# Second attention of a transformer tower: maxima over tiles of two PSUM banks with two results each, scores in a ring of three single banks

## What was changed

The maxima get four banks as two tiles of two banks (one tile for each job, both heads in it), and one reduction writes both heads' results. The value products move to bank 4. The ring becomes three single banks (5 to 7): every score tile of one head and 512 queries is an entry of its own, with its own wait for the bank, its own signal and its own exponential; the rows of maxima and the spread reciprocals are split in two entries each. The products of V that are made beside the first maxima jobs rotate through three banks in place of four.

```diff
...
         def slot(k):
-            return PS[:, 4 + 2 * (k % 2):6 + 2 * (k % 2), :]
+            return PS[:, 5 + k % 3, :]
         def psum_of(u):
             return PA[:, (NP + u % 2) * S:(NP + 1 + u % 2) * S]
...
         RING = []
         for s_ in range(STEPS):
             if s_ == 0:
-                RING.append(("M", 0))
+                RING += [("M", 0, x) for x in range(2)]
             if s_ % KB == KB - 1 and s_ < STEPS - 1:
-                RING.append(("M", s_ // KB + 1))
-            RING += [("C", s_, 0), ("C", s_, 1)]
+                RING += [("M", s_ // KB + 1, x) for x in range(2)]
+            RING += [("C", s_, 2 * hh + e) for hh in range(2) for e in range(2)]
             if s_ in SCALE_AT:
-                RING.append(("S",) + SCALE_AT[s_])
-        RING.append(("S", 1, 1))
+                RING += [("S",) + SCALE_AT[s_] + (x,) for x in range(2)]
+        RING += [("S", 1, 1, x) for x in range(2)]
         RING_NO = {key: k for k, key in enumerate(RING)}
         SCALE_NO = {key[1:]: n for n, key in enumerate(key for key in RING if key[0] == "S")}
...
             for n in range(NPAIR):
                 if n + 3 < NPAIR:
-                    sp.wait_ge(ring_ready, RING_NO["C", KB * n + KB - 1, 1] + 1)
+                    sp.wait_ge(ring_ready, RING_NO["C", KB * n + KB - 1, 3] + 1)
                     load_pair(n + 3)
                 if n == 6:
                     sp.wait_ge(consts, 8 + 2)
                 store_pair(n)
-            sp.wait_ge(exp_done, 2 * STEPS)
+            sp.wait_ge(exp_done, 4 * STEPS)
             sp.wait_ge(pv2_done, STEPS)
             sp.dma_start(WF2[:, 0], a["wfc2"]).then_inc(wfc2_loaded, 16)
             for t in range(TB):
...
             for t in range(TB):
                 act.wait_ge(q2_ready, 16 + t + 1)
                 nc.scalar.activation(V2[:, t // KB, t % KB, :, 0:D2],
-                                     PS[:, 4 + t % 4, 0:C].rearrange("p (h d) -> p h d", h=H), ACT.Copy)\
+                                     PS[:, 5 + t % 3, 0:C].rearrange("p (h d) -> p h d", h=H), ACT.Copy)\
                     .then_inc(q2_high, 1)
             for i in range(4):
                 act.wait_ge(q2_stored[i], 96)
             def rows_of_maximum(n):
-                k = RING_NO["M", n]
-                act.wait_ge(ring_ready, k + 1)
-                for e in range(2):
-                    at = 64 * e + 32
-                    nc.scalar.activation(q2p(n)[at:at + 2, :].rearrange("p (x n) -> p x n", x=2), slot(k)[at:at + 2, :, :],
-                                         ACT.Copy).then_inc(m_written, 1)
+                for x in range(2):
+                    k = RING_NO["M", n, x]
+                    act.wait_ge(ring_ready, k + 1)
+                    for e in range(2):
+                        at = 64 * e + 32
+                        nc.scalar.activation(q2p(n)[at:at + 2, HALF * x:HALF * x + HALF], slot(k)[at:at + 2, :], ACT.Copy)\
+                            .then_inc(m_written, 1)
             def copy_o2(n):
                 act.wait_ge(pv2_done, KB * (n + 1))
                 if n >= 2:
                     g, before = group_of(n - 2)
                     act.wait_ge(o2_in[g][n % 2], 16 * 12 * (before + 1))
-                nc.scalar.activation(O2S[n % 2], PS[:, 3, :], ACT.Copy).then_inc(o2_copied, 1)
+                nc.scalar.activation(O2S[n % 2], PS[:, 4, :], ACT.Copy).then_inc(o2_copied, 1)
             rows_of_maximum(0)
             for s_ in range(STEPS):
                 n, i = s_ // KB, s_ % KB
                 if i == KB - 1 and n < NPAIR - 1:
                     rows_of_maximum(n + 1)
-                for hh in range(2):
-                    k = RING_NO["C", s_, hh]
+                for x in range(4):
+                    k = RING_NO["C", s_, x]
                     act.wait_ge(ring_ready, k + 1)
-                    if hh == 0 and s_ >= 3:
+                    if x == 0 and s_ >= 3:
                         act.wait_ge(pv2_done, s_ - 2)
-                    nc.scalar.activation(prob2(s_)[:, :, HALF * hh:HALF * hh + HALF], slot(k), ACT.Exp).then_inc(exp_done, 1)
+                    nc.scalar.activation(prob2(s_)[:, x % 2, HALF * (x // 2):HALF * (x // 2) + HALF], slot(k), ACT.Exp)\
+                        .then_inc(exp_done, 1)
                 if i == 0 and n > 0:
                     copy_o2(n - 1)
             copy_o2(NPAIR - 1)
...
                 dve.wait_ge(b2_ready, w + 1)
                 if i == 0 and hh == 0 and n >= 2:
                     dve.wait_ge(nm2_done, n - 1)
-                for e in range(2):
-                    nc.vector.tensor_reduce(MC2[:, n % 2, i, e, hh:hh + 1], PS[:, (2 * w + e) % 3, :], AX.X, ALU.max)\
-                        .then_inc(row2, 1)
+                at = 2 * (w % 2)
+                nc.vector.tensor_reduce(MC2[:, n % 2, i, :, hh], PS[:, at:at + 2, :], AX.X, ALU.max).then_inc(row2, 1)
             def split_max2(n):
-                dve.wait_ge(row2, 32 * (n + 1))
+                dve.wait_ge(row2, 16 * (n + 1))
                 if n >= 2:
                     dve.wait_ge(mz2_ready, n - 1)
                 nc.vector.tensor_reduce(NM2[:, n % 2, :, :], MC2[:, n % 2, :, :, :], AX.X, ALU.max, negate=True)\
...
                 nc.vector.reciprocal(R2T[g][:, :], D2T[g][:, :]).then_inc(rec2_done, 1)
             def scale_outputs(b, g):
-                k = RING_NO["S", b, g]
-                dve.wait_ge(ring_ready, k + 1)
-                nc.vector.tensor_tensor(O2[:, g, b, :].rearrange("p (x n) -> p x n", x=2),
-                                        O2U[b][:, g, :].rearrange("p (x n) -> p x n", x=2), slot(k)[0:MROW, :, :], ALU.mult)\
-                    .then_inc(scaled, 1)
+                for x in range(2):
+                    k = RING_NO["S", b, g, x]
+                    dve.wait_ge(ring_ready, k + 1)
+                    cols = slice(HALF * x, HALF * x + HALF)
+                    nc.vector.tensor_tensor(O2[:, g, b, cols], O2U[b][:, g, cols], slot(k)[0:MROW, :], ALU.mult)\
+                        .then_inc(scaled, 1)
             def landed(g):
                 for j in range(2):
...
             raw = WF1
             Mh, Ml = QK[:, 0:2 * F], QK[:, 2 * F:4 * F]
             Zh, Zl = QK[0:MROW, 6 * S:6 * S + F], QK[0:MROW, 6 * S + F:6 * S + 2 * F]
-            dve.wait_ge(ring_ready, RING_NO["C", KB * 9 + KB - 1, 1] + 1)
+            dve.wait_ge(ring_ready, RING_NO["C", KB * 9 + KB - 1, 3] + 1)
             link(nc.vector.tensor_copy(Mh, raw))
-            dve.wait_ge(ring_ready, RING_NO["C", KB * 10 + KB - 1, 1] + 1)
+            dve.wait_ge(ring_ready, RING_NO["C", KB * 10 + KB - 1, 3] + 1)
             link(nc.vector.tensor_tensor(Ml, raw, Mh.bitcast(F32), ALU.subtract))
             dve.sem_inc(wl_done, 2)
...
             def v2_tile(t):
-                if t >= 4:
-                    pe.wait_ge(q2_high, 16 + t - 3)
+                if t >= 3:
+                    pe.wait_ge(q2_high, 16 + t - 2)
                 for c, (x, w, o) in enumerate(CH2):
-                    mm = pe.matmul(PS[:, 4 + t % 4, 0:C], x[:, P * t:P * t + P], w[:, o + 2 * C:o + 3 * C],
+                    mm = pe.matmul(PS[:, 5 + t % 3, 0:C], x[:, P * t:P * t + P], w[:, o + 2 * C:o + 3 * C],
                                    start=(c == 0), stop=(c == 4))
                 mm.then_inc(q2_ready, 1)
             def b2_job(w):
...
                 n, i, hh = w // 16, w % 16 // 2, w % 2
                 if w % 16 == 0:
                     pe.wait_ge(loaded2[n % 3], 32 * (n // 3 + 1))
-                if w >= 1:
-                    pe.wait_ge(row2, 2 * w - 1)
+                if w >= 2:
+                    pe.wait_ge(row2, w - 1)
                 for e in range(2):
                     at = slice(64 * e, 64 * e + 64)
-                    mm = pe.matmul(PS[:, (2 * w + e) % 3, :], q2p(n)[at, P * i:P * i + P], k2p(n)[at, HALF * hh:HALF * hh + HALF],
+                    mm = pe.matmul(PS[:, 2 * (w % 2) + e, :], q2p(n)[at, P * i:P * i + P], k2p(n)[at, HALF * hh:HALF * hh + HALF],
                                    start=True, stop=True)
                 mm.then_inc(b2_ready, 1)
             def slot_free(k):
-                if k < 2:
+                if k < 3:
                     return
-                kind = RING[k - 2][0]
+                kind = RING[k - 3][0]
                 if kind == "C":
-                    pe.wait_ge(exp_done, exps_up_to(k - 2))
+                    pe.wait_ge(exp_done, exps_up_to(k - 3))
                 elif kind == "M":
-                    pe.wait_ge(m_written, 2 * (RING[k - 2][1] + 1))
+                    pe.wait_ge(m_written, 4 * RING[k - 3][1] + 2 * RING[k - 3][2] + 2)
                 else:
-                    pe.wait_ge(scaled, SCALE_NO[RING[k - 2][1:]] + 1)
+                    pe.wait_ge(scaled, SCALE_NO[RING[k - 3][1:]] + 1)
             def m2_job(n):
-                k = RING_NO["M", n]
                 pe.wait_ge(mz2_ready, n + 1)
-                slot_free(k)
```

(46 more changed lines are left out.)

## What the kernel has to compute

```python
def reference(...):                      # 2 sequences x 1024 tokens, 192 channels
    h = tok(...)                         # three convolutions of one-hot ids, mask, layer norm
    h = h + attn1(layernorm(h))          # 12 heads of 64
    h = h + ffn(layernorm(h))            # holds the second attention, then an MLP
    return h

# the second attention (in ffn), per sequence: 12 heads of 16, 1024 tokens
def _attn_branch(xp, w_qkv, w_proj, b_proj, keep_heads, keep_ch):
    qkv = (xp @ w_qkv).reshape(B2, N, 3, H, hd).transpose(2, 0, 3, 1, 4)
    ...
    a = jax.nn.softmax(jnp.einsum('bhnd,bhmd->bhnm', q, k) * scale, axis=-1)
    o = jnp.einsum('bhnm,bhmd->bhnd', a, v).transpose(0, 2, 1, 3).reshape(B2, N, C)
    o = o @ w_proj + b_proj
    return o * cmask
# MLP with gelu follows; the second sequence sums three masked variants of both
```

## Where the time went without the edit

| | |
|---|---|
| median of 3 runs | 1397.12 us (1393.03 to 1399.19) |
| profiled execution: its own time | 1393.43 us |
| its span, mean granted TensorE clock | 1391.7 us, 0.915 |
| TensorE matmul / weight load busy | 1130.7 / 622.9 us |
| VectorE busy | 911.3 us |
| ScalarE busy | 642.1 us |
| window 1000 to 1100 us (inside the second attention): TensorE, VectorE, ScalarE busy, granted clock | 79.61, 84.33, 75.61 us, 1.00 |
| window 900 to 1000 us, the same | 82.55, 77.54, 53.53 us, 0.78 |
| maxima reductions (L1054), 384 | 247.0 us busy, 685 ns mean |
| exponentials (L771), 192 | 194.3 us busy, 1024 ns mean |

### One profiled run, no edit

One profiled execution on the slowest core, in us unless ns is written; L12 is line 12 of the kernel. 1 busy time (PEld: TensorE's weight loads), 2 busy tenths in 40 slices (PEclk: granted clock), 3 DMA queues, 4 the chain that ended last, 5 costly groups with the idle time before them and its releaser, 6 DMA issues.

```text
span 1391.7 us, 16102 instructions
## 1 busy us (share of the span) xinstructions
PE 1130.7 (81%) x5388; PEld 622.9 (45%) x5388; DVE 911.3 (65%) x1276; ACT 642.1 (46%) x979; POOL 491.2 (35%) x222
## 2 busy tenths in 40 slices
PE   2653888989898988998899994788778777876899
PEld 2653444444444444444444483552222222235788
DVE  5543477786877787777777656468888887626000
ACT  2430444444444443444444424227777776663333
POOL 2120556665766575665666721030000000001500
PEclk8686999999999998999999996759999998896899
DMA  3249422242222421233213000821121111000000
GB/s 115 64 107 136 120 65 61 53 102 66 53 60 55 103 60 45 60 84 74 60 45 87 20 1 17 292 94 34 36 66 38 38 65 36 5 7 19 24 12 12
DMA packets 43845, 86.78 MB, mean 62 GB/s; under 512 B 9782, under 2 KB 24441, under 8 KB 43561
## 3 DMA queue, kind: packets, MB, share of 16 engines
q1 hardware_dynamic: 31244, 79.75, 22.6%
q10 hardware_dynamic: 12544, 6.29, 1.6%
HBM read 26.15 MB, written 20.45 MB: 33 GB/s over the span
## 4 chain that ended last, share of the span: by engine, by line
PE 56%; DVE 23%; issue 10%; ACT 5%; DMA 2%; ACTq 2%; SPq 1%; DVEq 0%; POOL 0%; POOLq 0%
PE PS L1254 8%; PE PS L1424 6%; PE PS L1213 6%; PE PS L1378 6%; DVE MC L1054 5%; DVE MC L928 5%; PE PS L1198 5%; PE PS L1528 4%; PE PS L1296 4%; DVE MZ L934 4%; PE PS L1297 4%; PE PS L1491 3%; PE PS L1341 2%; ACTq L658 2%; PE PS L1411 2%
## 5 line engine op out<-in xcount | busy, mean ns | idle before, releaser
L563 POOL TENSOR_TENSOR PA<-PA 128x1024 f32<-128x1024 f32 x144 | 362.4, 2517 | 93.2 <-ACT PA L703 88.3
L703 ACT ACTIVATE PA<-PS 128x512 f32<-128x512 f32 x384 | 209.0, 594 | 290.5 <-PE PS L1297 281.7
L928 DVE TENSOR_REDUCE MC<-PS 128x1 f32<-128x1024 f32 x192 | 226.4, 1217 | 122.0 <-PE PS L1213 121.8
L1054 DVE TENSOR_REDUCE MC<-PS 128x1 f32<-128x512 f32 x384 | 247.0, 685 | 62.3 <-PE PS L1378 62.2
L771 ACT ACTIVATE PA<-PS 128x1024 f32<-128x1024 f32 x192 | 194.3, 1024 | 77.2 <-PE PS L1411 70.6
L1254 PE MATMUL PS<-PA,V 128*64 128x512 f32 x768 | 212.9, 634 | 0.0
L1296 PE MATMUL PS<-QK 128*128 128x512 f32 x384 | 159.8, 416 | 2.4 <-ACT QK L676 2.1
L1213 PE MATMUL PS<-QK 128*128 128x512 f32 x380 | 124.3, 439 | 41.6 <-DVE MC L928 41.4
L1378 PE MATMUL PS<-QK 64*128 64x512 f32 x384 | 106.1, 544 | 63.5 <-DVE MC L1054 55.3
L1297 PE MATMUL PS<-QK 98*128 98x512 f32 x384 | 156.9, 408 | 0.0
L523 POOL COPY BIG<-BIG 128x256 f32<-128x256 f32 x12 | 4.8, 401 | 405.6 <-ACT BIG L640 405.6
(11 more groups left out here) (160 smaller groups left out, 1468.7 us busy)
## 6 DMA issues: line engine op xcount, KB each, us to landing
QK<-HH SPq DMA_DIRECT2D x96, 256.0 KB, 4.8
QK<-LL SPq DMA_DIRECT2D x48, 256.0 KB, 4.6
VD<-BIG ACTq DMA_DIRECT2D x16, 384.0 KB, 5.0
V<-VD SPq DMA_DIRECT2D x12, 512.0 KB, 4.9
QK<-QI SPq DMA_DIRECT2D x12, 512.0 KB, 3.8
QK<-KI SPq DMA_DIRECT2D x12, 512.0 KB, 4.6
KI<-PA SPq DMA_DIRECT2D x12, 384.0 KB, 7.7
QI<-PA SPq DMA_DIRECT2D x6, 384.0 KB, 8.3
```

The lines of the kernel that those rows point to most:

```text
L563: nc.gpsimd.tensor_tensor(psum_of(j), prob(i), psum_of(j), ALU.add).then_inc(psum_step, 1)
L703: nc.scalar.activation(prob(i)[:, HALF * x:HALF * x + HALF], rotT[k % NROT], ACT.Exp)\
L928: nc.vector.tensor_reduce(MC[:, k % 2, i:i + 1], scoreB[i % 2], AX.XY, ALU.max, negate=True)\
L1054: nc.vector.tensor_reduce(MC2[:, n % 2, i, e, hh:hh + 1], PS[:, (2 * w + e) % 3, :], AX.X, ALU.max)\
```

## Expected

The prediction took the loop between reductions and the pairs refilling their banks as the bound. Steady steps save 22 us, run-up 2; row steps lose 3, last steps 3: 18 us less, 1379 us, 8 in 10 between 1364 and 1397.

## Timing with the edit

Run time went up by 1.1%.

The changed kernel takes 1414.68 us (median of 14 executions, 1400.68 to 1432.39) against 1395.89 us before (14 executions, 1389.40 to 1399.89). Its ratio is 1.0109, 95% interval 1.0075 to 1.0143; this leaves out as slow the three executions that lie more than 1.5% above the fastest, while the medians of all stand at 1.0135. So it is slower by 1.1 to 1.3%, where 1379 us was forecast. Its times also spread far more, 32 us against 10 us. The profiled execution took 1425.55 us, above the median (span 1423.8 us, mean granted clock 0.886), so a second trace, of an execution of 1413.77 us, stands among the experiments.

The account below looks back on a forecast made before the run.

Parts of the forecast that it names:

- the row step: Second attention, step with the maxima rows: from 4.18 us to about 4.5 us, 3 us worse over eleven.
- the last steps: Last eleven steps of the second attention: no reductions, they only pay for the smaller exponentials, 3 us.
- The steady step: Second attention: period falls from 2.94 us to 2.65 us, saving 0.29 us in about 75 steps, 22 us.
- The forecast loop: Steady step: fourth score tile waits for first exponential, then value products, next maxima pair, next first score tile: 2.65 us.
- The reduction over two banks with two results: VectorE, steady step: two reductions over 1024 columns, 1.18 to 1.22 us each, about 2.4 us a step.
- the exponential over 512 columns: ScalarE, steady step: four of 512 replace two 1024-wide ones, 0.54 to 0.59 us each, about 2.2 us.
- TensorE's 0.55 us wait for the reductions: Steady step: TensorE's 0.55 us wait before the next score pair goes with two double-bank tiles.
- The strongest other way: Ring of three single banks: TensorE waits for exponentials at several tiles a step; period 3.05 us, time 1411 us.

## Looking back

### Why the prediction was wrong

**The main cause is TensorE's clock.** The forecast was 18 us less, by a sum in which every term stood at full clock. Measured were 19 us more (1395.89 to 1414.68 us). Once in each pair of heads TensorE also makes the rows of maxima (the row step). With the ring of three single banks this step gets longer: ScalarE copies the rows in four halves in series (2.43 us, 2.06 before), two score tiles wait for them one after the other, and behind these waits the granted clock often falls from 2.4 to 1.2 GHz. Among the pairs it stays low for 3.4 to 6.8 us at a time (a pair of 26.0 to 27.3 us in place of 24.7), and behind the last row step through most of the last steps, 44 and 48 us in the two traces. In the trace close to the median the last steps alone hold the whole loss: 24.3 us more than before. With extra, useless matmuls put only into the row steps, the changed kernel took 1391.02 us, 0.9966 of the kernel before, where the change as it stands is at 1.0109: so the clock is worth about 1.4%, 20 us, and 24 us by the medians of all executions. That is over half of the 37 us between forecast and measurement; the rest are terms that were wrong at full clock, taken one by one below. The kernel before, with two more copies ahead of the row copies of each pair (2.06 us) and nothing else, lost 58 us where the copies alone explain about 25.

The Trainium skill, page "TensorE: Matmul & The Clock Gate", section "A second HAM failure mode: psum-queue depth-cycling", tells of a kernel (there with bf16 matmuls) that cycles through PSUM banks and idles briefly between groups of matmuls, so that the clock goes back and forth between its two levels. The traces here agree in kind: the waits are 0.41 and 0.50 us, and the clock goes to 0.50 behind them. They don't show where the line runs: the kernel before waits 0.55 and 0.43 us in its row step and keeps 1.00. The forecast had no rival of this kind, though the trace of the kernel before showed a mean of 0.50 from 900 to 920 us, while this attention was being prepared, and 0.66 from 1170 to 1190 us, inside it.

**The steady step: right mechanism, terms too small.** The forecast loop (first exponential, fourth score tile, value products, next maxima job, next first score tile) is the one that closes, and ScalarE, not VectorE, stands in it. It was priced at 2.65 us and takes 2.81. From the fourth score tile to the value products it is 0.42 us, not 0.25, and from the first score tile to its exponential 0.42, not 0.30; the exponential with the signals takes 0.65 us, not 0.79. Saved are 0.13 us a step, not 0.29: about 10 us in 75 steps in place of 22.

**The row step: undersized.** Forecast were 4.5 us; it takes 4.95 us with the clock kept up, 4.18 us before. It gives back 0.77 us a pair, over 8 us in eleven where 3 were forecast, and a pair at full clock saves only 0.25 us (24.95 to 24.70).

**The last steps: wrong.** They were said to pay only for the narrower exponentials, 3 us. They have no maxima jobs, but six of them have an output projection instead, and it stands between the value products and the next score tile, inside the new loop. The kernel before, at full clock (first column start, L1424 value products, L1443 projection):

```profile
1231.58 0.13 PEld L1424 LDWEIGHTS PS<-PA,BIG 128*17 128x17 f32 x8 [0.37 <-issue]
...
1232.57 0.62 PEld L1443 LDWEIGHTS PS<-WP,BIG 96*128 96x128 f32 x4 [0.85 <-issue]
...
1233.95 1.94 ACT L771 ACTIVATE PA<-PS 128x1024 f32<-128x1024 f32 x2 [0.55 <-PE PS L1411]
1234.07 0.13 PEld L1424 LDWEIGHTS PS<-PA,BIG 128*17 128x17 f32 x8 [0.36 <-issue]
```

and the changed kernel with the extra matmuls in its row steps, also at full clock (value products, projection, exponentials, value products):

```profile
1228.39 0.13 PEld L1433 LDWEIGHTS PS<-PA,BIG 128*17 128x17 f32 x8 [0.24 <-issue]
1229.37 0.62 PEld L1453 LDWEIGHTS PS<-WP,BIG 96*128 96x128 f32 x4 [0.85 <-issue]
...
1230.76 2.06 ACT L772 ACTIVATE PA<-PS 128x512 f32<-128x512 f32 x4 [1.37 <-PE PS L1420]
...
1231.83 0.13 PEld L1433 LDWEIGHTS PS<-PA,BIG 128*17 128x17 f32 x8 [0.24 <-issue]
```

2.49 us before, 3.44 us after. At half clock, in the changed kernel itself (first trace), it is 5.62 us:

```profile
1247.41 0.15 PEld L1427 LDWEIGHTS PS<-PA,BIG 128*17 128x17 f32 x8 [0.44 <-ACT PA L772]
...
1253.03 0.15 PEld L1427 LDWEIGHTS PS<-PA,BIG 128*17 128x17 f32 x8 [0.44 <-ACT PA L772]
```

With four ring banks all four score tiles of a step had room, and ScalarE idled 0.55 us a step; with three the fourth tile waits for the first exponential, and ScalarE idles 1.37 us. The stretch from the last row step to the last spread reciprocals takes 9.5 us more with the extra matmuls, where the clock is full for most of it, and 24 us more in the changed kernel as it runs. So some 10 us of it are the ring and some 15 us the clock. Why the clock, once down, stays down through these steps and comes back after some microseconds among the pairs is not shown.

**What the kernel before loses itself.** The eleven pairs of the kernel with extra matmuls take 11.0 us less than before, but 8.1 us of that are one pair (36.24 us before, 28.12 us after) in which the kernel before itself ran 16.7 us at half clock. Without that pair the change, at full clock, gains 3 us among the pairs, where the forecast had 19.

**What was right.** The reduction over two banks with two results costs 1219 ns, the same as with one result; the exponential over 512 columns 601 ns; TensorE's 0.55 us wait for the reductions is gone. With the three-bank ring alone, without the wide maxima tiles, the kernel took 1428.07 us (1.0259), so these tiles are worth 1 to 1.5% (13 us by the medians). With the four row copies shared between ScalarE and VectorE the whole change took 1371.67 us (0.9846), less than the 1379 us forecast for it without that.

**The strongest other way** that the forecast named, TensorE waiting for exponentials at several tiles a step until the steady period reaches 3.05 us, gave 1411 us, close to the measured time. That is luck: the steady period is 2.81 us at full clock. The loss is in the steps that the forecast treated as small change and in the clock.

### What to carry to other kernels

A sum of durations at full clock is only half a forecast when TensorE feeds several short loops: for every step that gets longer while TensorE waits, ask whether the clock survives it, and price its matmuls, and those of the steps behind it, at the lower level too (here each microsecond at half clock cost 0.35 to 0.39 us). If a wait can't be shortened, repeating a matmul in it is a cheap test of the clock (it was worth 20 us and more here); shortening the wait by sharing its work with another engine is the better remedy. When a ring gets fewer banks, look for the steps in which something extra stands inside the loop (here rows of maxima and projections), since they lose what the steady step gains.

### What the runs showed that was not expected

- TensorE's busy share does not foretell the clock: from 1000 to 1150 us the kernel before has 118 of 150 us busy and a clock of 1.00, the changed kernel 137 busy and 0.87. Nor do the lengths of the waits in the row step (0.41 and 0.50 us, against 0.55 and 0.43 us before). Which property of the work decides was not tried.
- Whether the clock falls after a given row step differs from execution to execution of the same kernel (after eleven of twelve row steps in one trace, after five in the other), and the times spread with it: 1400.68 to 1432.39 us, against 1386.69 to 1393.48 us with the extra matmuls.
- The repeated matmuls cost nothing measurable: 24.70 us a pair with them, 24.70 us in the pairs of the changed kernel in which the clock did not fall.
